# A two-layer language-model tower: the loop that inverts the sorted token order, in rounds of twenty picks instead of four

**Profiler page.** How to read it: one execution, slowest core, us unless ns; L and a number is a source line. 1 busy time by engine, 2 the same in 40 slices (tenths; PEclk the granted TensorE clock), 3 DMA queues, 4 the chain that set the end, 5 groups by cost and what they waited for, 6 DMA issues and landing times. The chain is left out here.

```text
span 1685.5 us, 58653 instructions
## 1 busy us (share of the span) xinstructions
PE 1570.7 (93%) x18950; PEld 1434.3 (85%) x18950; DVE 1274.9 (76%) x2781; ACT 1118.3 (66%) x3086; POOL 803.1 (48%) x1457
## 2 busy tenths in 40 slices
PE   4999999998379999999999999689999999999987
PEld 4888888886269999999999999578988988888973
DVE  5999999997875555555555555278999999999976
ACT  3999999996373333333334334278899999999951
POOL 5677777672013222222222322356677777777610
PEclk9999999999699999999999999779999999999976
DMA  3322222222117988888899889266666666666634
GB/s 94 106 72 71 71 72 71 72 74 55 54 41 206 261 255 258 256 256 260 253 258 256 253 259 247 77 211 206 220 232 235 238 226 231 235 239 226 218 99 150
DMA packets 217555, 302.35 MB, mean 179 GB/s; under 512 B 41597, under 2 KB 182610, under 8 KB 217490
## 3 DMA queue, kind: packets, MB, share of 16 engines
q1 hardware_dynamic: 200226, 263.01, 51.0%
q0 software_dynamic: 16032, 37.51, 8.2%
q10 hardware_dynamic: 1232, 1.00, 0.2%
HBM read 208.27 MB, written 93.15 MB: 179 GB/s over the span
## 5 line engine op out<-in xcount | busy, mean ns | idle before, releaser
L1089 ACT ACTIVATE prob<-ps_s,b1s 128x256 f32<-128x256 f32 x426 | 179.0, 472 | 345.0 <-PE ps_s L1056 306.7
L984 POOL DMA_INDIRECT xs<-zn_d,idx x71 | 68.8, 969 | 366.2 <-PE ps_t L1020 364.5
L1056 PE MATMUL ps_s<-xhi,w1hi_c 128*128 128x256 f32 x852 | 236.7, 296 | 1.6 <-ACT xhi L1082 1.6
L1056 PE MATMUL ps_s<-xhi,w1lo_c 128*128 128x256 f32 x852 | 226.9, 284 | 0.0
L1031 PE MATMUL ps_v<-probT,prob 128*128 128x192 f32 x852 | 208.3, 326 | 0.0
L1031 PE MATMUL ps_k<-probT,prob 128*128 128x192 f32 x852 | 208.1, 326 | 0.0
L417 PE MATMUL ps_q<-xT,wqk_c 128*128 128x128 f32 x1536 | 203.0, 284 | 3.0 <-ACT xT L659 2.2
L417 PEld LDWEIGHTS ps_q<-xT,wqk_c 128*128 128x128 f32 x1536 | 193.6, 199 | 7.2 <-issue 3.4
L640 ACT ACTIVATE kT<-ps_q,halves 128x128 f32<-128x128 f32 (+1 forms) x512 | 172.2, 364 | 3.3
L1056 PEld LDWEIGHTS ps_s<-xhi,w1hi_c 128*128 128x128 f32 x852 | 164.1, 193 | 2.0 <-ACT xhi L1082 2.0
L1056 PEld LDWEIGHTS ps_s<-xhi,w1lo_c 128*128 128x128 f32 x852 | 164.2, 193 | 0.0
(11 more groups left out here) (232 smaller groups left out, 4139.0 us busy)
## 6 DMA issues: line engine op xcount, KB each, us to landing
rel_d<-rpad SPq DMA_DIRECT2D x64, 864.0 KB
relb<-rel_d SPq DMA_DIRECT2D x64, 768.0 KB, 4.8
probT<-w2h SPq DMA_DIRECT2D x71, 576.0 KB
score<-w1h SPq DMA_DIRECT2D x71, 384.0 KB, 3.4
score<-w1h SPq DMA_DIRECT2D x142, 192.0 KB, 4.5
ys_d<-ys SPq DMA_DIRECT2D x71, 192.0 KB, 5.3
tok<-b2h SPq DMA_DIRECT2D x71, 96.0 KB
posb<-base_d SPq DMA_DIRECT2D x128, 48.0 KB, 2.7
```

The source lines that it names most:

```text
L1056: last = pe.matmul(dst, w, x, start=(k == 0), stop=(k == len(terms) - 1))
L1089: last = act.activation(hT[b][:, c, :], ps_s[:, j, (c % 2) * BLK:(c % 2) * BLK + BLK], ACT.Gelu, bias=b1s[b][:, c:c + 1])
```

**Timings so far.**

| what | value |
|---|---|
| time before, median of three runs | 1676.58 us (1675.99 to 1681.23) |
| the profiled execution: its time, its span | 1687.72 us, 1685.5 us |
| granted TensorE clock, mean over the span | 0.954 |
| TensorE matmul busy | 1570.7 us (93%) |
| VectorE busy | 1274.9 us (76%) |
| ScalarE busy | 1118.3 us (66%) |
| GpSimd busy | 803.1 us (48%) |
| instructions | 58653 |

**Computes.**

```python
def _L0_ffn_ref(x, W1, b1, W2, b2, Wr, br):      # x: [64, 128, 192]
    E = 8
    K = 2
    xf = x.reshape(-1, Dv)
    logits = xf @ Wr + br
    gates = jax.nn.softmax(logits, axis=-1)
    top_g, top_i = jax.lax.top_k(gates, K)
    out = jnp.zeros_like(xf)
    for e in range(E):
        w_e = jnp.sum(top_g * (top_i == e), axis=-1)
        h = jax.nn.gelu(xf @ W1[e] + b1[e], approximate=False)
        y = h @ W2[e] + b2[e]
        out = out + w_e[:, None] * y
    return out.reshape(Bv, Sv, Dv)
...
h = _L0_tok_ref(x, mask_BS_i1_0, ...)            # 64 x 128 tokens, width 192
h = h + _L0_attn_ref(_layernorm(h, axis=-1), ...)
h = h + _L0_ffn_ref(_layernorm(h, axis=-1), ...)
h = h + _L1_attn_ref(_layernorm(h, axis=-1), ...)
h = h + _L1_ffn_ref(_layernorm(h, axis=-1), ...)
return h
```

**Modification.**

`picks` keeps the four picks ahead of the loop and the four behind it, and the loop between them has twenty picks in a round, in 6 rounds instead of 30. The number of picks, their order, the work of each, the waits and the four buffers stay; a pick of the loop takes buffer n % 4. The helper is called by TensorE, ScalarE and VectorE, so the loops of all three change.

```diff
--- before.py
+++ after.py
@@ -917,14 +917,14 @@
         xhi, xlo = of_phase_d("xhi", [128, 2 * BLK], F32R), of_phase_d("xlo", [128, BLK], F32R)
 
         def picks(eng, body):
-
-            for p in range(4):
-                body(p, p)
-            with eng.Fori(0, PICKS // 4 - 2) as i:
-                for p in range(4):
-                    body(4 * i + (4 + p), p)
-            for p in range(4):
-                body(PICKS - 4 + p, p)
+            per = 20
+            for n in range(4):
+                body(n, n)
+            with eng.Fori(0, (PICKS - 8) // per) as i:
+                for n in range(per):
+                    body(per * i + (4 + n), n % 4)
+            for n in range(PICKS - 4, PICKS):
+                body(n, n % 4)
 
         def column_sums(pe, l):
             cols = slice(D, D + LOGITS[l])
```

**Predicted.** The prediction took ScalarE's picks, with a little lost at each round end, to pace a stage nothing overlaps. Removing 24 round ends at 0.11 us saves 2.6 us, giving 1674.0 us, range 1670.0 to 1679.0.

**Effect.** New time over old: 0.9963, so close to no change.

| | before | after |
|---|---|---|
| time, median (range) | 1676.58 us (1672.81 to 1681.23) | 1669.75 us (1666.17 to 1673.93) |
| ratio, 95% interval | | 0.9963 (0.9948 to 0.9979) |
| the same comparison twice more | | 0.9986 (0.9970 to 1.0002), 0.9978 (0.9963 to 0.9993) |
| profiled execution: its time, span, mean granted clock | 1687.72 us, 1685.5 us, 0.954 | 1666.17 us, 1664.4 us, 0.967 |

The changed kernel is faster: 0.37% in the first comparison, which is 6.2 us. The two later ones are told among the experiments. The three together, weighted by their intervals, give 0.9976 (0.9967 to 0.9984), a gain of 4.1 us (2.6 to 5.6). The two profiled executions differ by 21 us, far more than the medians, so their spans can't be subtracted; they have to be compared stage by stage.

The account below looks back on a forecast made before the run.

Parts of the forecast that it names:

- What the loop loses or gains arrives in full at the end: Picks stage: the sum completes only after the last pick and later stages wait, so the loop's change reaches the kernel's end.
- A round end costs 0.11 to 0.15 us, 24 of them 2.6 us: Picks loop: 24 of 30 round ends go, saving 2.6 us, at most 3.6 us.
- The start-to-start time of ScalarE's first picks: Ahead of the loop: three steps between ScalarE's first four picks took 0.93 us, 0.31 us each, taken as the floor.
- VectorE's last eight picks: From the loop into the picks behind it: 2.40 us, 0.30 each, used to size a round end.
- The pace is ScalarE's: Steady picks loop: ScalarE, busy 20.83 of 21 us with 63 picks, sets the pace, a little lost at round ends.
- The longer round has to be fetched again, 1 to 1.5 us at each end: Rival, picks loop: ScalarE and VectorE refetch at 6 ends or stall on new code, 6 to 9 us, ending about 1682 us.
- Within 0.3% is likeliest, 1674.0 us, 1670.0 to 1679.0: Whole kernel: a gain of 2.6 us, 0.16%; chance within 0.3% 0.78, faster 0.12, slower 0.10.

**Why the prediction was right in its direction and off in its size and its engine.**

The main cause of the gain is TensorE's round end. With rounds of four on all engines, four picks took 1.346 us; with rounds of twenty, twenty took 6.37 us, so a round end costs 0.09 us, and 24 of 30 went. With the longer rounds on TensorE alone twenty picks took 6.44 us and the kernel gained 0.23% (0.10 to 0.35%). On ScalarE alone (ratio 1.0007, 0.9990 to 1.0023) or on VectorE alone (1.0003, 0.9989 to 1.0017) four picks stayed at 1.35 us and no gain showed.

- "What the loop loses or gains arrives in full at the end": held, within the interval. With 48 picks more behind the 128 the stage grew by 16.7 us and the kernel by 15.6 us (11.7 to 19.6).
- "A round end costs 0.11 to 0.15 us, 24 of them 2.6 us": the right kind of cost, a little too large. Steady rounds give 0.09 us and 2.2 us; the traces of the kernel before and of the changed one, with the moment of the clock's rise taken out, give 2.25 us. The start-to-start time of ScalarE's first picks, 0.31 us, was a good reading of a pick without a round end (0.314 us); the 0.15 us came from VectorE's last eight picks at 0.30 us, which is below the 0.314 us that a pick then took. The Trainium skill, "Advanced Engine Details and Errata", section Control Flow Timing, puts a compare-and-branch at about 108 ns; by that figure 24 would be an estimated 2.6 us. The steady rounds of this case measure 90 ns, near it, and the measurement decides.
- "The pace is ScalarE's": this step failed. It was read from ScalarE being busy 20.83 of 21 us. But its spans overlap: in the trace of the kernel before, from 450 to 495 us, one lasts 0.405 us on the mean, and 63 of them start in 21 us, one every 0.33 us, so a full row doesn't show that the engine can't wait:

```profile
L1069 ACT ACTIVATE qT<-steps,seat 128x143 f32<-128x143 f32 x125 | 42.2, 405 | 2.4 <-PE ps_t L1001 1.8
```

  The row that told more was the waits: before the change, between 470 and 491 us, TensorE's weight load was idle 15 times, once in every round, and VectorE waited for TensorE 16 times:

```profile
PEld ps_t L1001 <- DVE kT L1174: 3.9, 15, 0.3
DVE kT L1174 <- PE ps_t L1001: 2.9, 16, 0.2
```

After the change the same 21 us have:

```profile
DVE kT L1174 <- PE ps_t L1001: 1.1, 6, 0.2
PEld ps_t L1001 <- DVE kT L1174: 0.9, 3, 0.3
```

  The profile names VectorE as what TensorE's weight load waited for; only the run with VectorE's own loop lengthened (ratio 1.0003) showed that its round end wasn't the cause. Why TensorE's round end is the one that is paid, and not that of ScalarE, was not traced further.
- "The longer round has to be fetched again, 1 to 1.5 us at each end": didn't happen. Rounds of twenty follow each other at 6.37 us with no idle stretch above 0.25 us on VectorE, and even with all 128 picks written out the stage was the shortest, 41.48 us. No run shows the price of 1 to 1.5 us. The Trainium skill, "Runtime: NRT & Kernel Launch", section Instruction fetch mechanics, ties such a stall to a branch whose target lies outside the window of pages held; by that rule these loops, without a stall, stay inside it, and the trace shows none.
- "Within 0.3% is likeliest, 1674.0 us, 1670.0 to 1679.0": the measured median, 1669.75 us, lies just below the range, a gain of 0.37% where 0.16% was forecast. The step that missed is the sum, which held the round ends and put everything else at nothing. Two more comparisons gave 0.14 and 0.22%, and the three together 4.1 us (2.6 to 5.6). Up to the second attention stage the traces show 2.3 us, so 1.8 us or so are left. Part of them goes with TensorE's clock. In 93 executions of the kernel before, of the later comparisons, a mean granted clock that is lower by 0.001 goes with 1.06 us more time. Set to equal clock by that slope, the changed kernel gains 2.5 us (1.6 to 3.4) and 3.5 us (2.1 to 4.8) in the two later comparisons, and the kernel before against itself reads 0.5 us slower (0.8 faster to 1.8 slower) instead of 2.3 us. This is a correction from run times on record, not an experiment. What is left above 2.3 us is within these intervals, so a second cause is not shown. None is excluded either. With nearly as much TensorE code but mostly rounds of four the kernel gained 0.18% (0.06 to 0.30%), 1.7 us (0.3 to 3.2) at equal clock, of which the picks explain 0.5 us. The last output loop was shorter in the three traces of the changed kernel (26.6, 26.6 and 27.6 us) than in the two of the kernel before (31.8 and 29.1 us), but with the longer rounds on VectorE alone, which gained nothing, it took 27.0 us too.

The first part of the picks hid part of the saving. In three traces of the changed kernel TensorE's clock rose from 0.50 to 1.00 between 3.7 and 6.6 us behind the first pick, and 3.4 and 3.75 us behind it in two of the kernel before. Each microsecond at 0.50 costs 0.37 us there, so the stage was shorter by 1.2 to 2.1 us in single traces and by 2.25 us at equal clock. The longer rounds are not shown to delay the rise: one of the three had it as early as before, and with 48 picks more behind the unchanged first 128, all in rounds of four, it came after 5.78 us.

**What to carry to other kernels.**

In a loop that several engines run together, with buffers for one round only, a round end on one engine can be paid by all: here TensorE's was, and those of ScalarE and VectorE by themselves were not. Lengthen that engine's loop first, since here it alone gave 0.29 of 0.36 us per twenty picks, 1.55 of 2.25 us over the stage. Find the engine from who stands idle once in each round and by lengthening one loop at a time, not from which row is fullest. And before a gain of a few microseconds in 1,700 is believed or explained, run the kernel against itself and compare the mean granted clocks: here that gave 0.22%, and 1.06 us for each 0.001 of clock.

**What the runs showed of the hardware.**

- A round end of a loop on TensorE costs 0.06 to 0.09 us here though the engine isn't at its peak: 44.88 - 43.33 = 1.55 us for 24 of them with TensorE alone, and 2.25 us with the two others as well, each of which showed no saving by itself.
- The same picks at TensorE's lower clock take 0.5 us each instead of 0.31 to 0.34 us, and the clock's rise behind the first pick varied from 3.4 to 6.6 us between executions, from 3.4 to 5.8 us where the picks up to it were those of the kernel before. The Trainium skill, "TensorE: Matmul & The Clock Gate", section Part 1: The HAM clock gate, describes an array that starts at half its clock after it has been idle; the windows ahead of the picks (0.50 from 420 to 451 us, TensorE busy 5.76 of the first 28 us) agree.
- Written out, with constants in place of registers, the stage was 42.63 - 41.16 = 1.47 us shorter than with rounds of twenty at equal clock, where six more round ends explain 0.56 us. The other 0.9 us, 7 ns a pick, may lie in what the loop works out for each pick; this was not taken apart.
